# Attention with denominators summed over four key tiles instead of eight, and all work beside the loop in a new order

**Profiler page.** One profiled execution on the slowest core, in us unless ns is written; L12 is line 12 of the kernel. 1 busy time (PEld: TensorE's weight loads), 2 busy tenths in 40 slices (PEclk: granted clock), 3 DMA queues, 4 the chain that ended last, 5 costly groups with the idle time before them and its releaser, 6 DMA issues.

```text
span 650.4 us, 8854 instructions; the slowest of 8 cores (638.3 to 650.4 us)
## 1 busy us (share of the span) xinstructions
PE 580.9 (89%) x2896; PEld 353.2 (54%) x2896; DVE 526.0 (81%) x845; ACT 291.1 (45%) x526; POOL 431.7 (66%) x413
## 2 busy tenths in 40 slices
PE   0689999998899999998999998887889998898997
PEld 0477545543345544453567454333335766567997
DVE  4948998798987989787686778997897968977774
ACT  1511355554555565553455643554446546511221
POOL 4500195783986889797384784795978979923650
PEclk9978888876688999997999997998889999998999
DMA  8053470006300070005300002600000010020001
GB/s 243 10 123 72 117 176 2 3 16 146 82 11 9 18 179 17 18 19 118 78 1 16 4 17 57 139 3 17 18 1 2 2 49 16 36 98 32 1 34 66
DMA packets 19490, 33.54 MB, mean 52 GB/s; under 512 B 6964, under 2 KB 8564, under 8 KB 19444
## 3 DMA queue, kind: packets, MB, share of 16 engines
q1 hardware_dynamic: 17700, 30.62, 19.3%
q10 hardware_dynamic: 1744, 2.36, 1.1%
HBM read 7.78 MB, written 3.15 MB: 17 GB/s over the span
## 4 chain that ended last, share of the span: by engine, by line
PE 54%; DVE 30%; issue 7%; DMA 3%; POOL 3%; ACT 2%; SPq 0%; DVEq 0%; ACTq 0%; POOLq 0%
DVE halfmax L1170 10%; PE score_t L766 10%; PE side L743 10%; PE acc_o L781 9%; DVE probsum L558 8%; PE side L840 6%; PE side L731 4%; PE side L715 4%; PE side L877 2%; DVE zw L601 2%; PE side L817 2%; DMA rden<-kp 1%; PE acc_d L797 1%; DMA y_first<-in_x 1%; DVE xn_lo L1147 1%
## 5 line engine op out<-in xcount | busy, mean ns | idle before, releaser
L943 ACT ACTIVATE probs<-score_t 128x512 f32<-128x512 f32 x384 | 214.7, 598 | 187.4 <-PE score_t L766 184.3
L558 POOL TENSOR_TENSOR probsum<-probsum,probs 128x512 f32<-128x512 f32 x210 | 291.8, 1421 | 8.9 <-ACT probs L943 8.8
L1170 DVE TENSOR_REDUCE halfmax<-side 128x1 f32<-128x512 f32 x384 | 245.2, 678 | 45.7 <-PE side L743 45.2
L743 PE MATMUL side<-kp,qp 96*128 96x512 f32 x384 | 165.2, 455 | 26.6 <-DVE halfmax L1170 23.0
L766 PE MATMUL score_t<-qp,kp 97*128 97x512 f32 x384 | 159.3, 456 | 5.1 <-ACT probs L943 5.0
L766 PEld LDWEIGHTS score_t<-qp,kp 97*128 97x128 f32 x384 | 76.8, 204 | 114.1 <-ACT probs L943 70.9
L743 PEld LDWEIGHTS side<-kp,qp 96*128 96x128 f32 x384 | 79.3, 207 | 79.5 <-DVE halfmax L1170 59.7
L781 PE MATMUL acc_o<-probs,v 128*32 128x512 f32 x768 | 114.3, 671 | 0.0
L558 POOL TENSOR_TENSOR probsum<-probs 128x512 f32<-128x512 f32 x35 | 49.7, 1446 | 84.6 <-ACT probs L943 47.4
L558 DVE TENSOR_TENSOR probsum<-probsum,probs 128x512 f32<-128x512 f32 x78 | 96.3, 1240 | 0.5 <-ACT probs L943 0.5
L1033 POOL TENSOR_TENSOR attn<-attn,rden 128x512 f32<-128x512 f32 x12 | 16.7, 1389 | 48.5 <-DMA rden<-kp 42.6
(11 more groups left out here) (160 smaller groups left out, 708.4 us busy)
## 6 DMA issues: line engine op xcount, KB each, us to landing
qp<-stage SPq DMA_DIRECT2D x72, 128.0 KB, 2.4
kp<-zw SPq DMA_DIRECT2D x72, 128.0 KB, 2.4
rden<-kp SPq DMA_DIRECT2D x11, 256.0 KB
attn<-in_x SPq DMA_DIRECT2D x4, 512.0 KB, 4.3
y_first<-in_x SPq DMA_DIRECT2D x3, 512.0 KB, 6.3
out_y<-y_first SPq DMA_DIRECT2D x3, 512.0 KB, 2.6
v<-in_x SPq DMA_DIRECT2D x3, 512.0 KB, 5.5
out_y<-v SPq DMA_DIRECT2D x3, 512.0 KB, 2.6
```

Of the source, the lines that this page charges most:

```text
L558: e.tensor_tensor(total, before, probs[:, u % PROB_RING, j, :], ALU.add).then_inc(done, 1)
L743: pe.matmul(ps[:], qp[0:3 * D, s, t // MT, j, t % MT * P:(t % MT + 1) * P], kp[0:3 * D, s, j, keys * QN:(keys + 1) * QN], start=True, stop ...
L943: act.activation(probs[:, u % PROB_RING, j, :], score_t[k % 2][:], ACT.Exp, scale=SCALE).then_inc(exp_done, 1)
L1170: dve.tensor_reduce(halfmax[:, half, col, keys:keys + 1], side[BANK["smax", a, k]][:], AX.X, ALU.max).then_inc(smax_read, 1)
```

**Timings so far.**

- Time, median of 3 runs: 656.37 us (647.0 to 657.55)
- Profiled execution, its own time: 652.16 us
- Its span on the slowest core (core 1): 650.4 us (638.3 to 650.4 over the cores)
- Mean granted TensorE clock, core 1 / the eight cores: 0.914 / 0.913 to 0.964
- Busy on core 1: TensorE, VectorE, ScalarE, GpSimd: 580.9, 526.0, 291.1, 431.7 us
- Chain that ended last: PE 54%, DVE 30%, issue 7%, DMA 3%, POOL 3%, ACT 2%

**Computes.**

```
# layer 0
h    = groupnorm(x)                                   # 32 groups
q, k, v = split(h @ qkv_w.T)
out  = softmax(q @ k.T * 32**-0.5) @ v                # for each head, 1024 x 1024
x    = x + out @ proj_w.T + proj_b
# layer 1: the 11 x 11 kernel of a channel is a weighted sum of 4 tents at learned points
x    = x + depthwise_conv(groupnorm(x), kernels, pad=5)
```

**Modification.**

`den` is done after every four key tiles, 24 times instead of 12, so that every fourth step has no addition instead of every eighth. One addition covers two heads (128 x 1024), and GpSimd does all four heads up to step 85, two of four after it. One `smax` follows each score matmul, with one more every eight steps; before, they were spread evenly over the steps up to 82. The reads of a projection's tile are placed in the list of their own, a quarter step behind its matmuls (`qk_hi`, `qk_lo`, `v_out`, `proj_out`, `turn_hi`, `turn_lo`, `shift`; they were done where the matmul stood). The matmuls of the output projection are placed group by group. The second image's values start at step 43 instead of 49, each `v` tile waiting for its own last reader. The convolution's part beside the loop starts at step 84 instead of 82. The diff, cut to its core:

```diff
-DEN_OF = 8
 DEN_LAG = 2
+ADD_HEADS = 2
+DEN_GROUPS = [(4, 4)] * 12
...
+DEN_FIRST = [KT * x + sum(sizes[:n]) for x, sizes in enumerate(DEN_GROUPS) for n in range(len(sizes))]
+DEN_LAST = [first - 1 for first in DEN_FIRST[1:]] + [LAST - 1]
+DEN_IN = [w for w, (first, last) in enumerate(zip(DEN_FIRST, DEN_LAST)) for _ in range(first, last + 1)]
...
+    def spread_tiles(first, last, tiles):
+        each = (last - first) / len(tiles)
+        for at, (pieces, after) in enumerate(tiles):
+            start, room = first + at * each, each - OUT_LAG * len(after)
+            for n, job in enumerate(pieces):
+                place(start + n * room / len(pieces), job)
+            last_piece = start + (len(pieces) - 1) * room / len(pieces)
+            for n, job in enumerate(after):
+                place(last_piece + (n + 1) * OUT_LAG, job)
+    def tiles_qk(a):
+        return [(qk(a, i), [("qk_hi", a, i), ("qk_lo", a, i)]) for i in range(4)]
+    def tiles_proj(b, qc):
+        return [([("proj", b, i, g) for g in range(GROUPS)], [("proj_out", b, i), ("stats", b, 1, i)])
+                for i in range(CT * qc, CT * (qc + 1))]
...
-    spread(0, LAST - STEPS + MAX_END, maxima(MAX_AHEAD, HALVES * MAX_UNITS))
+    n = MAX_AHEAD
+    for u in range(LAST):
+        here = [(slot + 0.5) / HG for slot in range(HG)] + ([0.95] if u % MAX_EXTRA == MAX_EXTRA - 1 else [])
+        for at in here:
+            if n <= HALVES * MAX_UNITS:
+                place(u + at, *maxima(n))
+                n += 1
     for a in range(2, ALL):
-        start = STEPS * a - QK_AHEAD + (X_LATE if a == GROUPS else 0)
-        spread(start, start + 8, [job for i in range(4) for job in qk(a, i)])
-        place(max(start + 8, STEPS * (a - 1) + 1), ("pack", a))
-    x_free = STEPS * 2 - QK_AHEAD + 8
+        spread_tiles(*QK_STEPS[a], tiles_qk(a))
+        place(max(QK_STEPS[a][1] + 0.5, STEPS * (a - 1) + 1), ("pack", a))
     second = stats_x(1)
     second.insert(second.index(("stats", 1, 0, 1)) + 1, ("load_x", 1, CT - 1, False))
-    spread(X_STATS, X_STATS + X_STATS_STEPS, second)
-    second = [(name, 1, at) for at in range(XN_PARTS) for name in ("norm_x", "xn_hi", "xn_rest")]
-    second.insert(second.index(("xn_rest", 1, QC - 1)) + 1, ("load_x", 1, 0, True))
-    spread(x_free, x_free + X_NORM_STEPS, second)
-    spread(LAST // 2 + 1, LAST // 2 + 1 + KT, [("v", 1, t) for t in range(KT)])
+    spread(X_STATS[0], X_STATS[1], second)
+    spread(X_STATS[1], X_STATS[1] + 3, group_norm(1, 0))
+    for at in range(XN_PARTS):
+        start = X_NORM[0] + at * (X_NORM[1] - X_NORM[0]) / XN_PARTS
+        place(start + 0.1, ("norm_x", 1, at))
+        place(start + 0.6, ("xn_hi", 1, at))
+        place(start + 1.1, ("xn_rest", 1, at))
+        if at == QC - 1:
+            place(start + 1.11, ("load_x", 1, 0, True))
+    spread_tiles(*V_SECOND, [([("v", 1, t)], [("v_out", 1, t)]) for t in range(KT)])
     for qc in range(QC):
-        start = divided(QC * (GROUPS - 1) + qc) + 0.5
-        spread(start + 1, start + 2, [(name, 0, qc, g) for g in range(GROUPS) for name in ("attn_hi", "attn_rest")])
-        spread(start + 2.5, start + 5.5, [job for i in range(CT * qc, CT * (qc + 1)) for job in project(0, i)])
-    spread(start + 6.5, start + 9.5, norm_y(0))
-    start = LAST - STEPS + MAX_END
-    spread(start - 6, start, weigh_first(0))
+        at = divided(QC * (GROUPS - 1) + qc) + 0.5
+        spread(at, at + 1.5, [(name, 0, qc, g) for g in range(GROUPS) for name in ("attn_hi", "attn_rest")])
+        spread_tiles(*PROJ_STEPS[qc], tiles_proj(0, qc))
+    spread(PROJ_STEPS[1][1] + 0.5, PROJ_STEPS[1][1] + 4, norm_y(0))
+    start = CONV_FROM
+    spread(start - 5, start, weigh_first(0))
     spread(start, LAST, [job for c in range(CONV_BESIDE) for job in conv(0, c)])
...
-        den = [("den", min(summed, LAST - 1) // DEN_OF)] if (
-            summed > 0 and summed % DEN_OF == DEN_OF - 1 or u == LAST + PV_LAG - 1) else []
-        add = [("add", u)] if u < LAST and u % DEN_OF else []
+        den = [("den", DEN_IN[summed])] if summed in DEN_LAST else []
+        add = [("add", u)] if u < LAST and u not in DEN_FIRST else []
...
-UNTIL = (0, .25, .25, .5, .8, 1)
+UNTIL = (.25, .5, .5, .75, 1, 1)
+OUT_LAG = .25
 V_FIRST = 4
-RECIP_STEPS = 3
-PACK_STEPS = 4
+RECIP_STEPS = 5
+PACK_STEPS = 2
 MAX_AHEAD = MAX_UNITS + 8
-MAX_END = 2
-QK_AHEAD = 26
-X_LATE = 1
-X_STATS, X_STATS_STEPS = 1, 9
-X_NORM_STEPS = 6
+MAX_EXTRA = 8
+QK_STEPS = {2: (0.5, 9.5), 3: (20, 32), 4: (34.5, 43), 5: (54.5, 59.5)}
+X_STATS = (0.5, 7)
+X_NORM = (10.5, 19)
+V_SECOND = (43, 50.5)
+PROJ_STEPS = ((50.5, 54.5), (60, 64))
+CONV_FROM = LAST - STEPS + 4
...
-def pool_heads(u):
-    return HG - 1 if u < DVE_ADDS_FROM else HG // 2
-DVE_ADDS_FROM = LAST - STEPS + DEN_OF
-POOL_ADDS = [sum(pool_heads(t) for t in range(u) if t % DEN_OF) for u in range(LAST + 1)]
-DVE_ADDS = [sum(HG - pool_heads(t) for t in range(u) if t % DEN_OF) for u in range(LAST + 1)]
+def pool_adds(u):
+    if u in DEN_FIRST:
+        return 0
+    return (HG if u < DVE_ADDS_FROM else HG // 2) // ADD_HEADS
+def dve_adds(u):
+    return 0 if u in DEN_FIRST else HG // ADD_HEADS - pool_adds(u)
+DVE_ADDS_FROM = LAST - STEPS + 6
+POOL_ADDS = [sum(pool_adds(t) for t in range(u)) for u in range(LAST + 1)]
+DVE_ADDS = [sum(dve_adds(t) for t in range(u)) for u in range(LAST + 1)]
...
-            u += u % DEN_OF == 0
-            heads = pool_heads(u)
-            if j < heads:
-                e.wait_ge(pool_summed, POOL_ADDS[u] + j + 1)
+            u += u in DEN_FIRST
+            n, by_pool = j // ADD_HEADS, pool_adds(u)
+            if n < by_pool:
+                e.wait_ge(pool_summed, POOL_ADDS[u] + n + 1)
             else:
-                e.wait_ge(dve_summed, DVE_ADDS[u] + j - heads + 1)
-        def add_up(e, u, j, done):
-            total = probsum[:, u // DEN_OF % SUM_RING, j, :]
-            e.wait_ge(exp_done, u * HG + j + 1)
-            if u % DEN_OF == 1:
-                if u >= SUM_RING * DEN_OF:
-                    e.wait_ge(den_done, u // DEN_OF - SUM_RING + 1)
-                before = probs[:, (u - 1) % PROB_RING, j, :]
+                e.wait_ge(dve_summed, DVE_ADDS[u] + n - by_pool + 1)
+        def add_up(e, u, n, done):
+            heads = slice(ADD_HEADS * n, ADD_HEADS * (n + 1))
+            total = probsum[:, 0, heads, :]
+            e.wait_ge(exp_done, u * HG + ADD_HEADS * (n + 1))
+            if u - 1 in DEN_FIRST:
+                if DEN_IN[u] > 0:
+                    e.wait_ge(den_done, DEN_IN[u])
+                before = probs[:, (u - 1) % PROB_RING, heads, :]
             else:
-                wait_summed(e, u - 1, j)
+                wait_summed(e, u - 1, ADD_HEADS * n)
                 before = total
-            e.tensor_tensor(total, before, probs[:, u % PROB_RING, j, :], ALU.add).then_inc(done, 1)
+            e.tensor_tensor(total, before, probs[:, u % PROB_RING, heads, :], ALU.add).then_inc(done, 1)
...
-                if t == 0 and b > 0:
-                    act.wait_ge(pv_done, GROUPS * STEPS * b)
+                if b > 0:
+                    act.wait_ge(pv_done, GROUPS * STEPS * b - KT + t + 1)
```

More of the change, by code:

```diff
@@ L106, in schedule, with maxima @@
     side = [[] for _ in range(LAST + PV_LAG)]
[L108 to L118, removed]
+    def maxima(n):
+        done = n // MAX_UNITS
+        if n == HALVES * MAX_UNITS:
+            return [("max_rows", HALVES - 1)]
+        return ([("max_rows", done - 1)] if n % MAX_UNITS == 2 and done > 0 else []) + [("smax", n // SMAX, n % SMAX)]
     def qk(a, i):
@@ L123, in stats_x, with group_norm @@
     def stats_x(b):
-        return [("stats", b, 0, part) for part in range(CT * 2)] + [("gn", b, 0, 0), ("gn", b, 0, 1)]
+        return [("stats", b, 0, part) for part in range(CT * 2)]
+    def group_norm(b, i):
+        return [("gn", b, i, 0), ("gn", b, i, 1), ("rstd", b, i), ("shift", b, i)]
     def norm_y(b):
-        return [("gn", b, 1, 0), ("gn", b, 1, 1), ("norm_weights", b)]
+        return group_norm(b, 1) + [("norm_weights", b)]
     def weigh_first(b):
@@ L132, in project, with turned @@
     def project(b, i):
-        return [("proj", b, i), ("stats", b, 1, i)]
+        return [("proj", b, i, g) for g in range(GROUPS)] + [("proj_out", b, i), ("stats", b, 1, i)]
+    def turned(b, c):
+        return [("turn", b, c), ("turn_hi", b, c), ("turn_lo", b, c)]
     def values(b, t):
-        return [("v", b, t)]
+        return [("v", b, t), ("v_out", b, t)]
     def conv(b, c):
@@ L141, in conv @@
         if c == 0:
-            jobs += [("turn", b, 0), ("turn", b, 1)]
+            jobs += turned(b, 0) + turned(b, 1)
         if c + 4 < CHUNKS:
@@ L145, in conv @@
         if c + 2 < CHUNKS:
-            jobs += [("turn", b, c + 2)]
+            jobs += turned(b, c + 2)
         jobs += [("conv", b, c)]
@@ L168, in spread @@
             place(first + (at + 0.5) * (last - first) / len(jobs), job)
-    order = stats_x(0)
```

(95 more changed lines are left out.)

**Predicted.** VectorE's side work was taken to hold TensorE in the loop, GpSimd's floor capping the gain. Waits of 22 us plus 7 us of order, less 7 us for products and 5 us at the floor: 17 us less, 639 us, range 618 to 664.

**Outcome.** Slower: a run takes 4.9% more time than it did.

| | before | after |
|---|---|---|
| Time, median of five runs, same chip | 654.39 us (647.0 to 657.55) | 687.15 us (681.4 to 689.41) |
| Ratio, 95% interval | | 1.0492 [1.0381, 1.0602] |
| Profiled execution, its own time | 652.16 us | 687.15 us |
| Spans over the cores | 638.3 to 650.4 us | 670.8 to 685.3 us |

A forecast was written before the change was run, and what follows sets the result against it.

The forecast's parts named there:

- Most of the 22 us of waits should go: Loop: TensorE's 22.4 us of waits for maxima to be read mostly vanish as VectorE adds fewer heads; 22 us counted.
- 12 x 1.42 = 17.0 us: GpSimd between denominators: twelve head additions, 19 us per four steps with product and division, a floor of 4.7 us a step.
- the 5 us that the sum set aside for meeting this floor: Loop: about 5 us lost where four quick steps meet GpSimd's floor of 4.7 us a step.
- The prediction's own way to the other side: Loop: GpSimd's additions and product set the pace, 1.2 us more per four-step group, 685 us; chance of slower 0.17.
- 14 us on TensorE, about half of it in time that is idle now.: TensorE in the loop: 12 more denominator products at 1.15 us each, 14 us, 7 us net.
- An estimated 7 us of looser order: Loop: reads a quarter step behind their matmuls no longer hold the engine's queue; 7 us gained.
- may take some back: Clock, 0.72 from 130 to 190 us: denser feeding of TensorE may cost some of the gain; no size given.

**Why the prediction was wrong.**

The measured time is 687 us where 639 us was forecast, outside the range of 618 to 664 us. Two causes are shown.

The main cause is the new way of summing the exponentials. With the third group's projection later (the second cause), the new order with the old way of summing took 641.7 us and with the new way 667.5 us: 25.8 us, about 4% of the time of before. The new way has two parts. Taking the additions away from VectorE costs most: with all of them on GpSimd up to step 85 and the products left at every eight steps, the kernel took 666.0 us, 24.3 us more than with the old way; with products every four steps the same move still cost 11.3 us, and 18 us where an addition covered one head, 9.1 us of waits for GpSimd's sums included. The twelve more products cost 14.6 us by themselves, and 1.5 us, which is within the noise, once the additions are on GpSimd.

What the move does is read from the traces. VectorE's instructions that read and write only SBUF were held until GpSimd's run of additions was over: five or six times on a core for 3 to 9 us each, 25 to 35 us in all with two-head additions, a 128 x 1 instruction once for 9.2 us instead of 0.16. Maxima and TensorE stood behind them: with the additions moved alone, TensorE's waits for maxima rose from 19.4 us (core 1) to 36.5 us (core 6), the longest from 1.9 to 8.5 us, and its idle time, in the mean of the cores, from 72.4 to 91.0 us. Its busy time rose too, from 562.9 to 570.8 us for the same matmuls, as the granted clock fell from 0.959 to 0.929. No run takes single held instructions away, so their share of the 24.3 us is argued.

The Trainium skill, "SBUF — State Buffer", section "Who interferes with whom", states that a VectorE instruction with two SBUF inputs contends with a GpSimd instruction that reads SBUF, and that one with at most one SBUF input, outside the modes that use both ports, does not. The trace agrees: five of the six held instructions on core 1 have two SBUF inputs, the sixth is a `tensor_scalar`, a kind for which that section names such a mode (no row shows whether it was in it), and the maxima, which read PSUM, kept their 0.68 us. The same section gives the shared ports to whoever issues first, for the whole instruction, while the other is blocked. The traces differ, with waits through three and four two-head additions and through six and eight one-head ones, and the measurement decides.

The second cause is one placing: the third group's projection at step 0.5 instead of 6. ScalarE waits 13.5 us for the staging tile to be free, since the 24 transfers of the second group are issued one after another and the last lands at about 92 us; TensorE stands idle for 12.9 us behind it. With the projection at step 4.5 the ratio to the kernel before fell from 1.0492 to 1.0301, 12.4 us; with this projection at step 0.5 and nothing else changed, the kernel before became 11.9 us slower.

Point by point:

- "Most of the 22 us of waits should go", because VectorE's need falls from 4.0 to 2.7 us a step. This step failed. VectorE had the time (it waits 113.4 us for maxima after, 34.8 us before), but the waits for it stayed at 23.8 us against 22.4: under half as many, the longest 5.4 us where it was 1.8. The cost of moving the additions, 24.3 us by itself, was put at nothing. Work removed from an engine was taken for waits removed, with no look at what the engine's remaining instructions share with the engine that took the work over.
- "12 x 1.42 = 17.0 us" of additions between products, a floor of 19 us for four steps. The size was off: two-head additions took 2.40 us, 1.20 us a head, so 14.4 us and a floor of about 16 us with product and division. It did not bind: GpSimd waited over 120 us for products, and TensorE only 2.2 us for GpSimd's sums. So the 5 us that the sum set aside for meeting this floor were not paid there either. The prediction's own way to the other side, in which GpSimd's chain becomes the loop's pace, gave 685 us; that this is close to the measured time is luck, as the runs do not bear out its reason.
- "14 us on TensorE, about half of it in time that is idle now." The 1.15 us were right (1.10 after), the half was not: with VectorE still adding one head, twelve more products cost 14.6 us where 7 were put, and TensorE's idle time fell by 1.4 us only (72.4 to 71.0).
- "An estimated 7 us of looser order": the order with the old sums and without the early projection gained 0.85% [0.52, 1.19], 5.5 us. The size was right for that order; which part of it gains is open, and as the change has it, with the early projection, the gain is lost.
- The early projection had no term at all. The sum did not ask when the transfers out of its staging tiles land.
- The clock "may take some back". For the whole change it took nothing that shows. Core 1 of before, at 0.914, is a poor measure: six of its eight cores had 0.952 to 0.964, and after, cores 0 to 3 had 0.925 to 0.941. But TensorE was busy 579.1 us on those four against 565.9 us on those six (means), 13.2 us more, which is what twelve products of 1.10 us are.

**What to carry to other kernels.**

When additions in SBUF move from VectorE to GpSimd, count the VectorE instructions that are left with SBUF operands on the path, however small, and look for runs of GpSimd work beside them: here a 0.16 us instruction cost up to 9 us. When work is placed earlier, look up when the buffer that it writes is free, that is, when the last transfer out of it lands, and not only where its inputs are ready; one in-order engine that stands at such a wait stops all behind it. And an engine with idle time does not show that its part of a chain is short: read the longest waits on it beside their sum.

**What the runs showed of the hardware that was not expected.**

- GpSimd can keep VectorE out of SBUF-to-SBUF work for a whole run of its instructions: 6.9 us through three additions of 2.4 us, 9.2 us through four, 6.8 us through six of 1.27 us and 9.8 us through eight. In the three kernels where VectorE adds one head of each step and products come every eight steps, no hold was over 3.2 us, although GpSimd ran up to 15.5 us without a pause; one of 4.2 us came where products were every four. The same two instructions took 0.92 us (128 x 3, line 1159) and 1.24 us (128 x 1, line 1171) in the new order with the old sums, where they took 6.7 and 9.2 us with the additions moved. What decides between the two is left open: in both cases GpSimd went from addition to addition without a pause.
- One addition of 128 x 1024 takes GpSimd 2.40 us, one of 128 x 512 takes 1.30 us in the mean where GpSimd does all of them, and 1.41 us beside VectorE's own additions. A two-head addition saves 0.2 us of 2.6; with one-head additions on GpSimd and a product every four steps the kernel was 9.2 us slower than with two-head ones.
- Twelve products of four 32-column matmuls each (eight records) cost 14.6 us, near the 13.8 us of their records, although TensorE was idle for 41.7 us between 75 and 605 us before: idle time of an engine did not absorb work placed elsewhere on it.
